# VectorE's order of work moved by some pairs, and the first sequence's even rows spread through DRAM

### Which function is being tuned?

```python
q = k = v = heads(xn)                       # 16 heads of 16
attn = softmax(causal(q @ k.T / 4)) @ v
even, odd = xn[:, 1:17][:, ::2], xn[:, 1:17][:, 1::2]      # 8 rows each
m1 = (even[:, :4, :, None] * odd[:, :4, None, :]).reshape(8, 1024, 256)
m2 = (even[:, 4:, :, None] * odd[:, 4:, None, :]).reshape(8, 256, 1024)
h = gelu(xn @ (W1 + scale * m1).T + b1)     # m1, m2 differ from sequence to sequence
out = x + attn + h @ (W2 + scale * m2).T + b2
```

### What was edited?

The constants say at which pair p VectorE does each preparation for the next sequence; a pair of numbers is for the two halves or the two feature blocks. `add_m1` and `scale_odd` go from p = 9 to 7, the second turn from 6 to 5, both `split_pair` from 10 and 11 to 9, `split_xt` from 13 to 11, `split_m1` from 14 to 13, `add_m2` from 15 and 16 to 14 and 15. The first half of `split_m2` stays at p = 17 but goes ahead of the emptying of that pair's slots. For the first sequence the 8 TensorE products and 2 ScalarE copies that spread the even rows go, and the store and the broadcast load that the other sequences use are issued for it too.

```diff
-LN_STATS, LN_RSTD, LN_APPLY, TURN_XN, SPLIT_PAIR, ADD_B2 = 1, 3, (3, 4), (4, 6), (10, 11), (7, 7)
-SCALE_ODD, ADD_M1, SPLIT_XT, SPLIT_M1, ADD_M2, COPY_V, SPLIT_M2 = 9, 9, 13, 14, (15, 16), 16, (17, 0)
+LN_STATS, LN_RSTD, LN_APPLY, TURN_XN, SPLIT_PAIR, ADD_B2 = 1, 3, (3, 4), (4, 5), (9, 9), (7, 7)
+SCALE_ODD, ADD_M1, SPLIT_XT, SPLIT_M1, ADD_M2, COPY_V, SPLIT_M2 = 7, 7, 11, 13, (14, 15), 16, (17, 0)
 ...
             def store_even(b):
+                sp.wait_ge(xn_ready if b else xn_half_ready, b + 1)
                 sp.dma_start(even_dram[b, :, :], xn[1:1 + 4 * NLORA:2, 0, :]).then_inc(even_out, 16)
 
             def load_even(b):
-                sp.wait_ge(even_out, 16 * b)
+                sp.wait_ge(even_out, 16 * b + 16)
                 sp.dma_start(even[:, :, :], even_dram[b, :, :].partition_broadcast(P)).then_inc(even_in, 16)
 ...
             load_w2(1)
+            store_even(0)
+            load_even(0)
             store_k(0, 0)
 ...
                     if b == 0:
-                        sp.wait_ge(first_rows, 2)
+                        sp.wait_ge(first_t, XT_USES)
                     load_x(b + 1)
 ...
-            copy_even(0)
             exps(0)
-            copy_even(1)
             exps(1)
 ...
-            pe.wait_ge(first_xt_lo, 2)
-            spread_even(0)
             scores_of(0)
-            pe.wait_ge(first_even, 1)
-            spread_even(1)
             scores_of(1)
 ...
             dve.wait_ge(w1_in, 16)
-            dve.wait_ge(first_even, 1)
+            dve.wait_ge(even_in, 16)
             for i in range(NLORA - 1):
                 first_w1_quarter(i)
 ...
+                    if p == SPLIT_M2[0] and more:
+                        dve.wait_ge(w2_half_free, b + 1)
+                        split_m2(0)
                     if b == 0 and p == 1:
                         dve.wait_ge(acc_in[0], 16 * QUARTERS)
 ...
                     if p not in bursts(b) and not end:
                         evac_slots()
-                    if p == SPLIT_M2[0] and more:
-                        dve.wait_ge(w2_half_free, b + 1)
-                        split_m2(0)
```

More of the change, by code:

```diff
@@ L262, in attention_ffn @@
         first_w1 = sem("first_w1")
-        first_rows, first_even = sem("first_rows"), sem("first_even")
         first_stacks = sem("first_stacks")
@@ L414, in _ @@
                     load_acc(b + 1)
-                    sp.wait_ge(xn_ready, b + 2)
                     store_even(b + 1)
@@ L483, in exps @@
                                    scores[:, half, :], ACT.Exp, scale=EXP_SCALE).then_inc(exp_done, 1)
[L485 to L489, removed]
             def gelus(b, c):
@@ L601, in ffn1 @@
                         pe.wait_ge(first_xt_lo, 3)
-                        pe.wait_ge(first_even, 2)
                 for m in range(first, until):
@@ L789, in add_m1 @@
                 dve.wait_ge(w1_in, 16 * b + 16)
-                dve.wait_ge(even_in, 16 * b)
+                dve.wait_ge(even_in, 16 * b + 16)
                 for t in range(DT):
@@ L802, in add_m2 @@
                 dve.wait_ge(w2_in[half], 16 * b + 16)
-                if b == 0:
-                    dve.wait_ge(first_even, 2)
                 step = HID // D
```

### What did one profiled run look like?

The page is one execution under the profiler, slowest core; times in us unless marked ns, Lnnn a source line. Parts: engine busy times, 40 slices in busy tenths (PEclk is TensorE's granted clock), DMA queues, the critical chain, the costliest instruction groups (busy, mean ns, idle before and its releaser), DMA issues.

```text
span 836.9 us, 17829 instructions
## 1 busy us (share of the span) xinstructions
PE 802.0 (96%) x6952; PEld 414.8 (50%) x6952; DVE 677.5 (81%) x1436; ACT 690.5 (83%) x748; POOL 247.7 (30%) x532
## 2 busy tenths in 40 slices
PE   3899999999999999999999999999999999999996
PEld 2534545545454554545445454454544555454453
DVE  6998999868998689877998689995899868973353
ACT  3798888888878897888878888788887888878884
POOL 2233143232422333133331324323143232422321
PEclk9999999999999999999999999999999999999999
DMA  6897665883759655696548865596566873712202
GB/s 220 198 218 155 158 183 170 140 184 113 183 152 200 117 172 119 174 194 145 159 103 197 171 160 151 136 167 164 141 181 171 141 168 119 193 27 51 64 1 38
DMA packets 248434, 123.41 MB, mean 147 GB/s; under 512 B 198504, under 2 KB 215456, under 8 KB 247456
## 3 DMA queue, kind: packets, MB, share of 16 engines
q1 hardware_dynamic: 245872, 121.07, 61.2%
q10 hardware_dynamic: 2480, 1.22, 0.5%
HBM read 81.30 MB, written 40.95 MB: 146 GB/s over the span
## 4 chain that ended last, share of the span: by engine, by line
PE 71%; DVE 25%; DMA 2%; issue 1%; ACT 1%; SPq 0%; DVEq 0%
PE o_ps L589 22%; PE work L610 20%; PE work L632 15%; PE scores L569 12%; DVE w_lo L776 4%; DVE w_first L812 3%; DVE xt_lo L776 3%; DVE xt_w L812 2%; DVE w_hi L773 2%; DMA xn<-x 2%; DVE o_sb L847 2%; DVE o_sb L851 1%; DVE acc L854 1%; DVE xt_hi L773 1%; DVE v_ones L784 1%
## 5 line engine op out<-in xcount | busy, mean ns | idle before, releaser
L482 ACT ACTIVATE probs<-scores 128x1024 f32<-128x1024 f32 x576 | 558.1, 1024 | 99.2 <-PE scores L569 99.1
L474 POOL TENSOR_SCALAR_AFFINE_SELECT probs<-probs 128x256 f32<-128x256 f32 x512 | 242.0, 492 | 566.9 <-ACT probs L482 563.3
L589 PE MATMUL o_ps<-probs,v_ones 128*17 128x512 f32 (+3 forms) x3072 | 282.9, 488 | 0.0
L569 PE MATMUL scores<-q_stack,k_stack 64*128 64x512 f16 (+3 forms) x1536 | 183.6, 328 | 1.3 <-ACT probs L482 1.1
L569 PEld LDWEIGHTS scores<-q_stack,k_stack 64*128 64x128 f16 x1536 | 58.8, 93 | 172.9 <-ACT probs L482 117.7
L589 PEld LDWEIGHTS o_ps<-probs,v_ones 128*17 128x17 f32 x3072 | 71.6, 97 | 133.4 <-issue 124.0
L610 PE MATMUL work<-xt_hi,w_hi 128*128 128x512 f32 x256 | 106.8, 417 | 13.4 <-DVE o_sb L861 10.4
L632 PE MATMUL work<-g_hi,w_hi 64*128 64x512 f32 x512 | 109.0, 422 | 0.0
L847 DVE STREAM_TRANSPOSE o_sb<-o_ps 128x512 f32<-128x512 f32 x64 | 45.6, 712 | 75.7 <-PE o_ps L589 75.1
L632 PE MATMUL work<-g_hi,w_lo 64*128 64x512 f32 x512 | 106.2, 411 | 0.0
L632 PE MATMUL work<-g_lo,w_hi 64*128 64x512 f32 x512 | 104.5, 405 | 0.0
(11 more groups left out here) (73 smaller groups left out, 609.4 us busy)
## 6 DMA issues: line engine op xcount, KB each, us to landing
q_dram<-xt_pair SPq DMA_DIRECT2D x31, 512.0 KB, 4.6
q_stack<-q_dram SPq DMA_DIRECT2D x62, 256.0 KB, 4.1
k_stack<-k_dram SPq DMA_DIRECT2D x124, 128.0 KB, 4.0
w<-w1t SPq DMA_DIRECT2D x8, 1024.0 KB, 7.8
k_dram<-xt_pair SPq DMA_DIRECT2D x16, 512.0 KB, 3.1
acc<-x SPq DMA_DIRECT2D x32, 256.0 KB, 6.2
out<-acc SPq DMA_DIRECT2D x126, 64.0 KB, 2.3
xn<-x SPq DMA_DIRECT2D x30, 256.0 KB, 4.2
```

Of the source, the lines that this page charges most:

```text
L474: pool.affine_select(out=blk, in_=blk, compare_op=ALU.is_ge, fill=0.0, base=0, pattern=[[0, 2], [1, P]], channel_multiplier=-1).then_inc(m ...
L482: act.activation(probs[:, slot % RING, 2 * half:2 * half + 2, :].rearrange("p h q -> p (h q)"), scores[:, half, :], ACT.Exp, scale=EXP_SCA ...
L569: last = pe.matmul(scores[:, half, h * BANK + at:h * BANK + at + n], k_stack[rows, g % 2, half, kb * P:(kb + 1) * P], q_stack[rows, g % 2, ...
L589: last = pe.matmul(o_ps[VW * j:VW * j + VC, half, q0 % BANK:q0 % BANK + n], v_ones[:, kb, heads_of(g).start + 2 * j, :], probs[:, slot % R ...
```

### What were the times without the change?

| | |
|---|---|
| time, median of 3 runs | 836.98 us (836.76 to 837.06) |
| the profiled execution's own time | 838.62 us |
| its span | 836.9 us |
| PE busy | 802.0 us, 96% |
| DVE busy | 677.5 us, 81% |
| ACT busy | 690.5 us, 83% |
| chain that ended last, by engine | PE 71%, DVE 25%, DMA 2% |
| store of a turned half (`xt_dram<-xn_turned`), median to landing | 3.3 us |
| one of the 16 loads of `xt` (`xt_w<-xt_dram`), median to landing | 2.7 us |
| broadcast load of the even rows, median to landing | 5.0 us |

### Did it help?

Run time went up by 2.9%.

| | before | with the change |
|---|---|---|
| time, median | 837.02 us (836.76 to 838.57, 4 runs) | 861.97 us (859.98 to 863.01, 4 runs) |
| ratio | | 1.0291, 95% interval 1.0269 to 1.0314 |
| span of the profiled execution | 836.9 us | 861.3 us |
| PE busy | 802.0 us | 813.2 us |
| mean granted clock of TensorE | 0.998 | 0.975 |

The kernel is 25 us slower. The forecast was 842 us with a range of 832 to 849: the right side, but far too small.

A forecast was written before the change was run, and what follows sets the result against it. The prediction took TensorE to bound the kernel and summed 837 - 10 + 11 + 4 + 1 = 843 us, said as 842.0 us because some waits may overlap, range 832 to 849 us.

The forecast's parts named there:

- The waits at the sequence ends vanish, minus 10 us: Between sequences, TensorE's seven waits for VectorE to empty the FFN bank, 10.4 us in all, would vanish: minus 10 us.
- VectorE waits at pair 7 for the loads of `xt`: At pair 7, scaling odd rows and adding m1 wait for `xt`, ahead of emptying slot 17; TensorE waits about 1.8 us.
- Six sequences at 1.8 us and the first at 4 us, 15 us in all: TensorE's new waits from pair 7: about 1.8 us each in six sequences, 11 us, plus 4 us in the first.
- The price of TensorE's standing is the time that it stands: TensorE's new waits entered the sum only as their length, 11 us and 4 us, with no clock term.
- The start costs 1 us: At the start VectorE gains 0.63 us, but the 1 MB broadcast goes ahead of Q and K stores: 1 us loss.

### Why the kernel is slower, and where the prediction failed

The main cause: the new order lets VectorE wait, at pair 7 of each of the first seven sequences, for the loads of `xt` from DRAM (27.4 us of waiting in all, 0.9 of them in the first), with the emptying of the attention's and the FFN's accumulators queued behind it. TensorE, which bounds the kernel, then stands seven times, 21.9 us in all, and its clock falls behind each stand, from 2.4 GHz to 1.2 GHz for a part of the next 7 us (mean granted clock there 0.56 to 0.79, where 1.00 is the full clock). That costs some 14 us more. With VectorE's new order alone the kernel took 860.4 us, with the new start alone 838.2 us. With `add_m1` (the addition of the first weight product, m1) kept at pair 7 but using the odd rows of the sequence before, which need no load, it took 831.9 us, 30 us less than the changed kernel.

Step by step:

- **The waits at the sequence ends vanish, minus 10 us.** Right: none of the 10.4 us is left. With the wait for the loads taken away the kernel was 0.6% faster than before (0.9924 to 0.9956), so this gain is real, and half of what the 10.4 us promised arrives even with one wait of 3.9 us still in the first sequence.
- **VectorE waits at pair 7 for the loads of `xt`.** Right in mechanism. In the second sequence, from which the forecast was worked out, TensorE's wait of 1.95 us agrees with the 1.8 us foreseen, in part by luck: the first half of `xt` was in place 12.4 us after the issue of the first store (184.66 - 172.29), where 12.7 were counted, and scaling the odd rows and adding m1 took 4.1 us, where 3.55 were counted. The forecast's own terms (eight loads of 0.68 us and 2.7 us to landing from 169.3) also give 177.4 for the landing and not 177, and with that a wait of about 2.1 us.
- **Six sequences at 1.8 us and the first at 4 us, 15 us in all.** Too small: 21.9 us. The first sequence had 5.1 us. The other six had 16.8 us, 2.8 us each, and two terms account for the 1 us: the chain from the first store's issue to the first half of `xt` took 12.4 us in the second sequence but 13.0 to 14.1 us in the five behind it (mean of six 13.35, counted 12.7), and scaling the odd rows and adding m1 took 3.9 to 4.35 us (mean 4.1, counted 3.55). One sequence of the trace before was taken for all. In the first sequence VectorE waited only 0.9 us for the loads; with m1's input there already 3.9 of the 5.1 us stayed, so there it is mostly the work that is in the way. The forecast had seen that VectorE has less slack there.
- **The price of TensorE's standing is the time that it stands.** This step failed, and it is the larger miss. The sum had no term for the clock. In the 7 us behind each of the seven waits the mean granted clock was 0.59, 0.76, 0.76, 0.76, 0.56, 0.76 and 0.79, which is 14 us of work at the full clock that is lacking, as an estimate; behind the third wait products that take 0.39 us took 0.63. With the order alone, the same 6952 instructions kept PE busy 813.6 us in place of 802.0. With the gap filled by 12.3 us of repeated, useless products the kernel fell from 862.0 to 852.0 us, and in the six sequences where 1.7 us of standing or less was left the granted clock stayed at 1.00. The Trainium skill ("TensorE: Matmul & The Clock Gate", "What's actually happening") says that the array's clock is gated by how busy it has been, between 1.2 and 2.4 GHz; the traces agree, with 1.00 throughout the stage in the kernel before and 0.56 to 0.79 behind the waits.
- **The start costs 1 us.** Close enough not to matter: the new start alone gave a ratio of 1.0009 (1.0000 to 1.0019). VectorE won 1.0 us, the stacks came 0.7 us later. The spreading products had also kept TensorE busy: from 20 to 30 us the granted clock is 0.62 in the changed kernel and 1.00 before. What of the measured ratio is due to that was not tried by itself.

Sum with the measured terms: 21.9 us of new waits, minus 10.4, plus 15.2 for the clock (11.2 more busy time and 4.0 for the products taken out), minus those 4.0, plus 1.7 for PE's other waits, is 24.4, the difference of the spans. The clock's 15.2 holds some of the start as well; with the start alone PE was busy 799.2 us, so 14.0 of it go with the new order. With the order alone in place the busy time grew by 11.6 us beside 20.0 us of waits.

What the change meant to use was there: in the second sequence VectorE had an idle stretch of 4.63 us ahead of the emptying of slot 17, and scaling the odd rows and adding m1 take 3.5. But the stretch was no free slot for work whose input arrives at its end; and in the first sequence it was only 1.02 us long. Putting `scale_odd` and `add_m1` one pair later, behind the emptying, took the wait away and gave 840.8 us, still 0.4% above before: the work then stands right ahead of both splits for Q and K at pair 9, and TensorE waits 9.9 us for VectorE's copies. That these two together are the reason is read from that trace and not tried. Which order of the whole would keep the gain without either wait was not tried.

### What carries over to other kernels?

Before work is moved into an idle stretch of an engine that works in order, find when its inputs land, not only how long the work is: add up the chain of stores and loads from its new start, and look at all iterations, since each late landing stops everything queued behind. Where the granted clock falls behind a gap on TensorE, price the gap at more than its length: compare the granted clock and the busy time of the same instructions before and after. A good test for "wait or work" is to keep the work in place and give it an input that is there already.

### What did the runs show of the hardware?

- A stand of TensorE of 1.8 to 5.2 us cost again more than half of its length here: 21.9 us of waits came with 14.0 us more busy time (against the kernel with the new start alone), and 20.0 us with 11.6 us. In both kernels the 7 us behind each of the seven waits have a mean granted clock of 0.56 to 0.79, and the 7 us after that 1.00.
- Seven waits of 1.49 us in the kernel before, and six of 0.66 to 1.72 us behind repeated products, left the clock at 1.00. TensorE was also busier ahead of them (8.5 of the last 10 us in the kernel before, 7.1 in the third sequence of the changed one), so these runs do not show the length of a wait by itself to decide.
- The time from a gap to the slow products differs: behind the 2.94 us of the third sequence the first two products were still fast, behind the 2.95 us of the fifth the first was slow (0.50 and 0.79 us).
- The chain from the second turn's start through its store and eight loads of 64 KB took 9.5 to 10.6 us in the same kernel. Eight issues at about 0.68 us make over half of it. A single load landed 2.8 us after its issue in the median. The Trainium skill ("DMA: Bandwidth & Descriptors", "Anatomy of one DMA — SWDGE (gpsimd) path") puts about 2 us of fixed cost on a transfer whatever its size, for DMAs issued from GpSimd, where those of this chain are issued from SyncE; by that, two dependent transfers would take 4 us at least, as an estimate, and the 2.84 us that VectorE waited for the first store alone, and the 9.5 us or more of the chain, lie above these 2 and 4 us.
